# Time mixing and experts as two stages: tokens gathered into blocks of one expert each, and denominators inverted by logarithm, exponential and a Newton step

### Which function is being tuned?

```python
def step(carry, kv_t):                      # time mixing: k = x, v = ctx_2048, over 256 steps
    aa, bb, pp = carry
    kt, vt = kv_t
    ww = u + kt
    q = jnp.maximum(pp, ww)
    e1 = jnp.exp(pp - q)
    e2 = jnp.exp(ww - q)
    y_t = (e1 * aa + e2 * vt) / (e1 * bb + e2)
    ww2 = pp + w
    q2 = jnp.maximum(ww2, kt)
    e1b = jnp.exp(ww2 - q2)
    e2b = jnp.exp(kt - q2)
    new_carry = (e1b * aa + e2b * vt, e1b * bb + e2b, q2)
    return (new_carry, y_t)
...
E, K = (NUM_EXPERTS, EXPERTS_PER_TOK)       # 8, 2; inner width 256
scores = jnp.einsum('btd,de->bte', x, router_w).astype(jnp.float32)
routing_weights, routing_idx = jax.lax.top_k(jax.nn.softmax(scores, axis=-1), K)
routing_weights = (routing_weights / jnp.sum(routing_weights, axis=-1, keepdims=True)).astype(x.dtype)
...
gate = jnp.einsum('bted,edf->btef', dispatched, gate_proj)
up = jnp.einsum('bted,edf->btef', dispatched, up_proj)
act = jax.nn.silu(gate) * up
expert_out = jnp.einsum('btef,efd->bted', act, down_proj)
return jnp.einsum('bted,bte->btd', expert_out, combine_weights)
```

### What was edited?

The last stage becomes two functions. The first (time_layer) does the time mixing of the eight sequences, writes the normalised rows to DRAM, chooses the experts, counts the tokens of each with small matmuls, and scatters the token numbers by indirect DMA into a table with room for each expert. It splits the experts' weights, one expert in each sequence, all low parts on POOL. The reciprocal on DVE is replaced by Ln and Exp on ACT and two DVE operations of a Newton step; the logarithms of the weights are formed by full-tile subtractions on DVE and Relu and Exp on ACT. The second (experts_layer) reads the plan, gathers 39 blocks of 128 tokens by indirect DMA, multiplies each by the weights of its one expert, with the tokens as the stationary operand and gate and up in one product of 512 columns, and stores the rows. The last part gathers the two rows of each token, weighs and adds them and closes the layernorm.

```diff
+TILES = B * NT
+ROOM = B * L
...
+def time_layer(k, x_in, x_out, table):
...
+                    last = pe.matmul(r_ps[:, (2 + col) * EXPERTS:(3 + col) * EXPERTS], lhs[:], hot_b[:, i, :], start=start, stop=(i == 1),
+                                     skip_group_check=True)
+                last.then_inc(counted, 1)
+            turn_keys(0)
+            turn_values(0)
+            for b in range(B):
+                if b + 1 < B:
+                    turn_keys(b + 1)
+                    turn_values(b + 1)
+                if b:
+                    score_experts(b - 1)
+                turn_back(b)
+                if b:
+                    count(b - 1)
+            score_experts(B - 1)
+            count(B - 1)
 
...
+            def exps(b):
+                act.wait_ge(w_steps, 4)
+                act.wait_ge(keep_log, b + 1)
+                for t in range(KT):
+                    last = act.activation(keep[:, t, 1:L + 1], keep[:, t, 1:L + 1], ACT.Exp, scale=-1.0, bias=w[:, t:t + 1])
+                last.then_inc(kept, 1)
+                act.wait_ge(add_log, b + 1)
+                act.activation(after(add), after(add), ACT.Exp).then_inc(added, 1)
+                act.wait_ge(now_log, b + 1)
+                for t in range(KT):
+                    last = act.activation(past[:, t, :], now[:, t, :], ACT.Relu, bias=u[:, t:t + 1])
+                last.then_inc(past_steps, 1)
+                for t in range(KT):
+                    last = act.activation(now[:, t, :], now[:, t, :], ACT.Relu, scale=-1.0, bias=neg_u[:, t:t + 1])
+                last.then_inc(now_steps, 1)
+                act.wait_ge(past_steps, b + 1)
+                act.activation(past[:], past[:], ACT.Exp, scale=-1.0).then_inc(pasted, 1)
+                act.wait_ge(now_steps, b + 1)
+                act.activation(now[:], now[:], ACT.Exp, scale=-1.0).then_inc(nowed, 1)
+
+            def guess_inverse(b):
+
+                act.wait_ge(den_done, b + 1)
+                act.activation(guess[:], den[:], ACT.Ln).then_inc(den_log, 1)
+                act.wait_ge(den_log, b + 1)
+                act.activation(guess[:], guess[:], ACT.Exp, scale=-1.0).then_inc(guessed, 1)
+
...
+            values(0)
+            exps(0)
+            for b in range(B):
+                if b + 1 < B:
+                    keys(b + 1)
+                guess_inverse(b)
+                if b:
+                    split_x(b - 1)
+                if b + 1 < B:
+                    values(b + 1)
+                    exps(b + 1)
+                if b:
+                    odds_of(b - 1)
+                split(b)
+            split_x(B - 1)
+            odds_of(B - 1)
 
...
+            def maximum(b):
                 dve.wait_ge(k_done, b + 1)
-                dve.wait_ge(past_log, b)
                 dve.tensor_tensor_scan(line(pp), line(w_all), line(key), START, ALU.add, ALU.max).then_inc(pp_done, 1)
                 dve.wait_ge(pp_done, b + 1)
 
-                for t in range(KT):
-                    last = dve.scalar_tensor_tensor(keep[:, t, 1:L + 1], pp[:, t, 0:L], w[:, t:t + 1], pp[:, t, 1:L + 1], ALU.add, ALU.subtract)
-                last.then_inc(keep_log, 1)
-
-                for t in range(KT):
-                    last = dve.scalar_tensor_tensor(q[:, t, :], key[:, t, 1:L + 1], u[:, t:t + 1], pp[:, t, 0:L], ALU.add, ALU.max)
-                last.then_inc(q_done, 1)
-                dve.wait_ge(q_done, b + 1)
-                for t in range(KT):
-                    last = dve.scalar_tensor_tensor(now[:, t, :], key[:, t, 1:L + 1], u[:, t:t + 1], q[:, t, :], ALU.add, ALU.subtract)
-                last.then_inc(now_log, 1)
-
...
-            def invert(half):
-                def piece(b, n, par):
-                    d = den[:, 2 * half:2 * half + 2, :]
-                    dve.wait_ge(den_done, b + 1)
-                    dve.reciprocal(d, d).then_inc(inv_done, 1)
-                    if half:
-                        dve.wait_ge(num_done, b + 1)
-                        dve.wait_ge(inv_done, 2 * (b + 1))
-                        dve.tensor_tensor(num[:], num[:], den[:], ALU.mult).then_inc(y_done, 1)
-                return piece
-
...
+            def quotient(b):
+                step = Steps(dve, newton_steps, 2 * b)
+                dve.wait_ge(guessed, b + 1)
+                step(dve.tensor_tensor(den[:], den[:], guess[:], ALU.mult))
+                step(dve.scalar_tensor_tensor(den[:], den[:], 2.0, guess[:], ALU.subtract, ALU.mult))
+                dve.wait_ge(num_done, b + 1)
+                dve.scalar_tensor_tensor(num[:], num[:], -1.0, den[:], ALU.mult, ALU.mult).then_inc(y_done, 1)
+
...
+
...
+                dve.wait_ge(counted, b + 1)
...
+                step(dve.tensor_tensor(place, counts(2, 4), row_of(k.run, NT), ALU.add))
+                dve.tensor_tensor(k.run[:], r_ps[:, 4 * EXPERTS:5 * EXPERTS], k.run[:], ALU.add).then_inc(goal_done, 1)
+                for s in range(2):
+                    step(dve.tensor_tensor(chosen[:], place, tiles(k.hot[s], b), ALU.mult))
+                    step(dve.tensor_reduce(goal[:, s, :], chosen[:], AX.X, ALU.add))
+                if b > 1:
...
+            for b in range(B):
+                sums(b)
+                if b + 1 < B:
+                    maximum(b + 1)
+                if b:
+                    split_x(b - 1)
+                quotient(b)
+                if b:
+                    route(b - 1)
+                close_time(b)
+                if b:
+                    send(b - 1)
+            split_x(B - 1)
+            route(B - 1)
+            send(B - 1)
 
...
+            def logs(b):
                 pool.wait_ge(pp_done, b + 1)
-                pool.wait_ge(sum_steps, 4 * b)
+                if b:
+                    pool.wait_ge(sum_steps, 4 * (b - 1) + 1)
...
+            def products(b):
                 pool.wait_ge(v_done, b + 1)
                 pool.wait_ge(added, b + 1)
+                if b:
+                    pool.wait_ge(sum_steps, 4 * (b - 1) + 2)
                 pool.tensor_tensor(after(add_v), after(add), val[:], ALU.mult).then_inc(add_v_done, 1)
                 pool.wait_ge(nowed, b + 1)
-                pool.wait_ge(num_done, b)
...
+            def root(b):
+                pool.wait_ge(var_ready, b + 1)
+                pool.tensor_tensor(rstd[:], var[:], k.neg_half[:, 0:NT], ALU.pow).then_inc(rstd_ready, 1)
+
+            def send(b):
+
+                pool.wait_ge(goal_done, 2 * (b + 1))
+                pool.wait_ge(cleared, 16)
+                for s in range(2):
+                    for i in range(NT):
+                        pool.indirect_dma_start(table, bass.IndirectOffsetOnAxis(ap=goal_i[b % 2][:, s, i:i + 1], axis=0),
+                                                token[:, NT * b + i:NT * b + i + 1], None).then_inc(sent[b % 2], 16)
...
-                pool.wait_ge(split_hi, 3 * e + 3)
-                pool.tensor_tensor(part(2, e, 1), raw[2][:], part(2, e, 0), ALU.subtract).then_inc(split_down, 1)
...
+            logs(0)
+            products(0)
+            for b in range(B):
+                if b + 1 < B:
+                    logs(b + 1)
+                    products(b + 1)
+                root(b)
+                if b:
+                    send(b - 1)
+                split(b)
+            send(B - 1)
+            for par in range(2):
+                pool.wait_ge(sent[par], 64 * (B // 2))
+
+
+def experts_layer(k, x_in, ys, table, x_out):
...
+            for j in range(BLOCKS):
+                sp.wait_ge(y_kept, j + 1)
+                sp.dma_start(ys[j * P:(j + 1) * P, :], y[j % 2][:]).then_inc(y_stored[j % 2], 16)
...
+            def turn_x(j):
...
+                    pe.wait_ge(xt_lo, j - 1)
+                for t in range(KT):
+                    last = pe.transpose(xt_ps[j % 2][:, t * P:(t + 1) * P], xg[j % 2][:, t * P:(t + 1) * P], k.ident[:])
+                last.then_inc(turned, 1)
+
+            def gate_up(j, e, ts):
+                for t in ts:
+                    last = split_matmul(pe, gu_ps[j % 2][:], [z[:, t, :] for z in xt[j % 2]], [z[:, bass.ds(e, 1), t, :] for z in k.w_gu],
+                                        t == 0, t == KT - 1)
+                return last
+
+            def turn_h(j):
...
+                    pe.wait_ge(ht_lo, j - 1)
+                for f in range(FT):
+                    last = pe.transpose(ht_ps[j % 2][:, f * P:(f + 1) * P], h[j % 2][:, f * P:(f + 1) * P], k.ident[:])
+                last.then_inc(h_turned, 1)
+
+            def down(j, e):
...
+                    pe.wait_ge(y_kept, j - 1)
+                for f in range(FT):
+                    last = split_matmul(pe, y_ps[j % 2][:], [z[:, f, :] for z in ht[j % 2]], [z[:, bass.ds(e, 1), f, :] for z in k.w_down],
+                                        f == 0, f == FT - 1)
+                last.then_inc(down_done, 1)
+            pe.wait_ge(blocks_known, 1)
+            turn_x(0)
+            e_last = None
```

(211 more changed lines are left out.)

414 lines of the change are left out of this document (273 added, 141 removed).

### What did one profiled run look like?

How to read it: one execution, slowest core, us unless ns; L and a number is a source line. 1 busy time by engine, 2 the same in 40 slices (tenths; PEclk the granted TensorE clock), 3 DMA queues, 4 the chain that set the end, 5 groups by cost and what they waited for, 6 DMA issues and landing times. The chain is left out here.

```text
span 2825.1 us, 58275 instructions
## 1 busy us (share of the span) xinstructions
PE 2338.0 (83%) x20574; PEld 1715.1 (61%) x20777; DVE 1944.1 (69%) x3800; ACT 1090.2 (39%) x2624; POOL 846.2 (30%) x748
## 2 busy tenths in 40 slices
PE   4699999999999999995735599989852788898888
PEld 4587777777777777772312355555522566666665
DVE  5556666666666565755868577777848987777884
ACT  3344444434443434342434176666622322212211
POOL 0044434344444444443202011111212433313231
PEclk8799999999999999997867799999965999999999
DMA  4500000000000000004313200001012300000000
GB/s 180 171 1 1 23 0 22 0 22 0 22 0 22 0 22 0 16 0 152 119 68 111 75 8 24 24 23 38 16 53 89 105 16 23 23 24 23 16 1 16
DMA packets 59547, 109.54 MB, mean 39 GB/s; under 512 B 4437, under 2 KB 13809, under 8 KB 58641
## 3 DMA queue, kind: packets, MB, share of 16 engines
q1 hardware_dynamic: 59408, 107.75, 11.0%
HBM read 86.77 MB, written 20.97 MB: 38 GB/s over the span
## 5 line engine op out<-in xcount | busy, mean ns | idle before, releaser
L130 PE MATMUL bc_ps<-xt_hi,win_hi 128*128 128x256 bf16 x1024 | 279.6, 273 | 0.0
L130 PE MATMUL bc_ps<-xt_lo,win_hi 128*128 128x256 bf16 x1024 | 279.5, 273 | 0.0
L130 PE MATMUL bc_ps<-xt_hi,win_lo 128*128 128x256 bf16 x1024 | 279.4, 273 | 0.0
L727 POOL TENSOR_TENSOR ys_lo<-y,ys_hi 128x256 bf16<-128x256 f32 x128 | 86.1, 672 | 608.5 <-ACT ys_hi L598 608.5
L722 POOL TENSOR_TENSOR mixs_lo<-mix,mixs_hi 128x768 bf16<-128x768 f32 x128 | 211.2, 1650 | 138.7 <-ACT mixs_hi L594 138.7
L591 ACT ACTIVATE decay<-decay 128x768 f32<-128x768 f32 x128 | 108.3, 846 | 297.3 <-DVE decay L631 297.3
L618 DVE TENSOR_TENSOR xv_lo<-xz_ps,xv_hi 128x256 bf16<-128x256 f32 x128 | 54.2, 423 | 216.2 <-ACT th L589 216.2
L616 DVE TENSOR_TENSOR bc_lo<-bc_ps,bc_hi 128x512 bf16<-128x512 f32 x128 | 88.4, 691 | 138.3 <-ACT bc_hi L586 135.1
L130 PE MATMUL xz_ps<-win_hi,xt_hi 128*128 (+1 forms) x1024 | 178.1, 219 | 0.0
L130 PE MATMUL xz_ps<-win_hi,xt_lo 128*128 (+1 forms) x1024 | 178.1, 219 | 0.0
L130 PE MATMUL xz_ps<-win_lo,xt_hi 128*128 (+1 forms) x1024 | 178.1, 219 | 0.0
(11 more groups left out here) (409 smaller groups left out, 7530.0 us busy)
## 6 DMA issues: line engine op xcount, KB each, us to landing
in_rows<-in_L_attn_W_in_dram SPq DMA_DIRECT2D x16, 1024.0 KB, 5.5
out_rows<-in_L_attn_W_out_dram SPq DMA_DIRECT2D x4, 1024.0 KB, 11.7
x_sb<-in_x_dram SPq DMA_DIRECT2D x8, 512.0 KB, 4.4
res<-in_x_dram SPq DMA_DIRECT2D x8, 512.0 KB, 3.8
x_scratch<-res SPq DMA_DIRECT2D x8, 512.0 KB, 2.8
cx_x<-x_scratch SPq DMA_DIRECT2D x8, 512.0 KB, 5.0
cx_c<-in_ctx_dram SPq DMA_DIRECT2D x8, 512.0 KB, 5.8
cx_res<-x_scratch SPq DMA_DIRECT2D x8, 512.0 KB, 3.8
```

The lines of the kernel that those rows point to most:

```text
L130: last = pe.matmul(out, lhs[i], rhs[j], start=start and n == 0, stop=stop and n == len(PARTS) - 1, skip_group_check=not check)
L727: pool.tensor_tensor(ys[1][:], y[:], ys[0][:], ALU.subtract).then_inc(y_lo, 1)
```

### How fast was the old version?

| | us |
|---|---|
| median of three runs | 2823.86 |
| the profiled execution | 2826.87 |
| span of its trace | 2825.1 |
| first instruction of the last stage starts at | 2110.18 |
| so the last stage takes (2825.1 - 2110.18) | 714.9 |
| busy over the span: PE / DVE / ACT / POOL | 2338.0 / 1944.1 / 1090.2 / 846.2 |
| granted TensorE clock, mean of the span | 0.918 |

### Did it help?

Faster: a run takes 2.9% less time than it did.

| | before | after |
|---|---|---|
| median, run side by side (us) | 2826.82 (2822.57 to 2830.1) | 2744.39 (2741.12 to 2746.39) |
| span of the trace (us) | 2825.1 | 2743.5 |
| mean granted TensorE clock | 0.918 | 0.857 |

The ratio is 0.9708, with a 95% interval of 0.9689 to 0.9727: 82 us less. Everything ahead of the last stage is unchanged; the last stage begins at 2110 us in both traces and took 714.9 us before and 633 us after.

What follows compares the result with a forecast made beforehand. The prediction took PE to bound the old last stage, with DVE next and setting the price of the time mixing standing alone. It summed 340 + 20 + 205 + 85 = 650 us against 715, 65 us less: 2760 us, range 2705 to 2825.

Steps and rivals of the forecast that it cites:

- TensorE bounds the stage before: Last stage before, 715 us of the 2825: PE busy 89 of 100 us at clock 0.95 bounds it, DVE at 78 next.
- a pair costs 7.8 us: Experts before: one expert and sequence equals 36 matmuls of 512 columns at 0.22 us each, 7.8 us.
- the estimate of 500 us for the pairs: Experts before: 64 pairs of expert and sequence at 7.8 us of matmuls each take 500 us.
- 6.7 us of reciprocals for a sequence: Time mixing on DVE: reciprocals of 6.7 us go; three passes at 1.2 to 1.4 us replace them and the old product.
- 38 us for a sequence of time mixing: Time part after: DVE about 33 us plus about 5 waiting for ACT; 305 for eight, 340 with first loads and last routing.
- 20 us for the plan: Between time part and blocks: the plan, the table and the first gather take about 20 us.
- 205 us for the blocks: Expert blocks after: 39 blocks, each 3.9 us of matmuls and about 1 us of transposes, with small waits, 205 us.
- 10 us for a sequence in the last part: Last part: POOL adds 2.4 us and issues four gathers; estimated 10 us for a sequence, 85 in all.
- The prediction's four parts: Last stage after: time part 340, plan and first gather 20, blocks 205, last part 85, together 650 us against 715.
- The way in which the prediction could have failed: Indirect DMAs and engine handoffs cost more: 46 us for a sequence of time part, 14 in last part, near 2855 us.

### Why the prediction came out right

The forecast was 2760 us, in a range of 2705 to 2825, and the kernel took 2744.39, against 2826.82 before.

**Main cause: the expert work that is no longer done.** Before, all eight experts ran on all tokens, 64 pairs of sequence and expert, and TensorE with the routing between sequences set most of the pace. With the time mixing left out of the old kernel altogether, its last stage still took 633 us (that the new stage is as long is chance). Now 39 blocks of 128 gathered rows take 182 us, 4.54 us each, and with the plan (16 us) and the last part (85.5 us) what follows the time part takes 283 us, 350 less. The time part takes most of it back: the time mixing cost 82 us in the old kernel, 24 of them ahead of the first expert; standing alone, with the routing and the splitting of the experts' weights in it, it takes 350 us, 268 more. 350 - 268 = 82 us is the measured gain. This sum must come out, as it sorts the lengths of the same stages; what tests the cause is the loop itself. Eighteen more blocks in it took the whole gain away again, 82 us for 18 blocks (2826.54 us).

**The prediction said that TensorE bounds the stage before and that a pair costs 7.8 us.** Right in the main. From one pair to the next it was 7.83 us when the time mixing was left out. What the estimate of 500 us for the pairs leaves out is 11 us between two sequences and 41 us of first weights: the experts alone took 633 us. The sum of the prediction did not need this number, since it started from the measured 715 us.

**The prediction counted the inversion only in DVE's sum: 6.7 us of reciprocals for a sequence go, three short passes come.** That it is a small part is right. With the reciprocals put back in the new kernel it took 11 us more (2755.45 us); the new inversion alone made the old kernel 13 us slower (2836.18 us). The logarithm and the exponential behind it cost two table loads for each sequence, 1283 ns each in the trace. The Trainium skill, page "ScalarE: Activation LUTs", section "What ACT_TABLE_LOAD costs", gives the same 1283 ns for a load; on that the trace agrees. The section adds a drain of about 1380 ns to each switch, and here the trace differs: in the old kernel with the new inversion the load began 0.01 us after the operation ahead of it, and the logarithm 0.02 us after the load.

**The prediction had 38 us for a sequence of time mixing, 33 of DVE and 5 of waiting for ACT, and 340 us in all.** The size was nearly right, 40.3 us and 350 us, but by luck: the parts were wrong and their errors cancelled. From one scan te_bb (2281.47) to the next (2321.76) DVE is busy for 37.9 of 40.3 us and waits for ACT for 0.3 us. Of the 37.9 us some 27 are work at the short times of the same passes, less than the 33; about 10 us, which the prediction had put at nothing, are six passes stretched by POOL. That POOL would be busy for 25 us beside DVE was foreseen (25.2), what it does to DVE was not. In the timeline (start, duration):

```profile
2289.47 2.39 POOL L2123 TENSOR_TENSOR ex_w_gu_lo<-te_raw_gate,ex_w_gu_hi 128x1024 bf16<-128x1024 f32 x1
2289.80 3.15 DVE L1997 TENSOR_TENSOR te_num<-te_num,te_now_v 128x1024 f32<-128x1024 f32 x1
...
2291.83 3.10 POOL L2123 TENSOR_TENSOR ex_w_gu_lo<-te_raw_up,ex_w_gu_hi 128x1024 bf16<-128x1024 f32 x1
...
2292.87 4.22 DVE L1974 TENSOR_TENSOR_SCAN te_pp<-te_w_all,te_key 128x1028 f32<-128x1028 f32 x1
...
2298.96 3.33 POOL L2094 TENSOR_TENSOR te_add<-te_key,te_pp 128x1024 f32<-128x1024 f32 x1
...
2300.01 3.37 DVE L1980 TENSOR_TENSOR te_now<-te_key,te_pp 128x1024 f32<-128x1024 f32 x1
```

The POOL split that began at 2289.47 ended at 2291.86; the DVE add, 1.22 us when alone, ended at 2292.95, 1.1 us after it. The second split ended at 2294.93; the scan, 2.29 us alone, ended at 2297.09. The POOL subtraction ended at 2302.29 and DVE's pass at 2303.38. Each time DVE does nearly its whole work once POOL has finished. With POOL's splits left out (a second copy on ACT in their place) the kernel took 2706.91 us, 37 us less, and the scan 2.29 us each time. The Trainium skill, page "SBUF — State Buffer", section "SBUF: two separate sides", describes such an exclusive lock on a pair of ports that DVE shares with GpSimd, held for the whole instruction; the times agree with it. The prediction had taken long mean values for two scans (3.5 and 2.6 us, where 2.3 is the short time) from the old trace without asking what stood beside them, and plain ones for the rest.

**The prediction had 20 us for the plan and 205 us for the blocks.** It was 16 and 182 us. The blocks were the largest miss. PE needs six matmuls three times, 3.9 us, and 0.65 us for the six transposes, 4.54 us in all; the prediction had about 1 us for the transposes and put small waits on top, of which there are none: PE was busy 179.8 of 182 us.

**The prediction had 10 us for a sequence in the last part, set by POOL and its indirect DMAs, and 85 us in all.** It was 85.5 us. That POOL leads is right, that the total fits is in part luck, as the 10 us had been taken from a plain load. POOL issues a gather in about 0.95 us, one every 1.25 us; four of them, the sum of two rows (2.35 us) and the root (0.7 us) make 8.4 to 9.0 us for a sequence, with gaps of at most 0.6 us from 2660.8 to 2721. Six sequences pass at that rate. The rest is 2.8 us until the first gather, 9.7 us of gathers for the first two sequences, and 22 us behind the last gather, where POOL mostly waits, first for a load of x, and the last rows are closed and stored.

**The sum.** The prediction's four parts make 650 us, the measured ones 633. The time part came out 10 us longer and the blocks 23 us shorter than forecast, so the errors ran against each other and the total missed by 17 us.

**The way in which the prediction could have failed** (46 us for a sequence of time mixing, 14 in the last part, 2855 us) did not come: 40.3 and some 8.5 us were measured.

### What carries over to other kernels?

Before taking work off a bounding engine, find out what was hidden beside it: here experts that took 350 us less brought 82 us, since a time mixing that cost 82 us became a part of 350. Change the order of work only where the saving covers that, and check it by adding the work back in doses. When a DVE pass takes two or three times as long as others of its size, look at what POOL does in the same microseconds, before looking for a wait.

### What did the runs show of the hardware that was not expected?

- In the time part, DVE passes with two SBUF inputs and POOL's passes over SBUF did their work one after the other: a DVE pass of 1.22 us that started while POOL worked ended about 1.1 us after POOL's instruction, and took up to 3.37 us. Where DVE read one of its inputs from PSUM, neither side was held: te_xt_lo took 1.21 us and the POOL product that began 0.2 us after it 2.18 us, its shortest time. Nor was a reduction over 16 elements, which has one input (0.17 us while a POOL product ran). The scaling of te_x, one input of 512 elements, was held in one sequence: 0.54 us in most cases, it took up to 2.35 us beside the splits. The waits view shows none of it, since it is counted as busy time.
- Even a DVE operation on 16 elements, 0.17 us when alone, took 1.92 us beside one POOL product. In the last sequence it began 0.65 us ahead of three splits in a row and ended 0.05 us after the third (they ran from 2437.37 to 2443.63):

```profile
2436.72 6.96 DVE L2030 TENSOR_TENSOR ex_hot<-te_score,te_top 128x16 f32<-128x16 f32 x1
```

- The logarithm and the exponential that follows it took a table load each (two groups of eight loads, 1283 ns each), in the kernel after and in the old kernel with the new inversion.
- With TensorE busy 67.5 of 340 us its granted clock was 0.52, and it rose again within the first block: the matmuls lay 0.42 us apart at 2476.7 to 2480.5 and 0.21 us apart from 2481.3 on. What the slow clock of the time part cost was not tried; that it was little is argued from DVE, which led there and waited for PE for 3.0 of the 340 us.
